# Self-attention: two blocks of output products issued earlier on TensorE

**Trace summary.** How to read it: one execution, slowest core, us unless ns; L and a number is a source line. 1 busy time by engine, 2 the same in 40 slices (tenths; PEclk the granted TensorE clock), 3 DMA queues, 4 the chain that set the end, 5 groups by cost and what they waited for, 6 DMA issues and landing times.

```text
span 1214.5 us, 20658 instructions
## 1 busy us (share of the span) xinstructions
PE 1131.9 (93%) x7220; PEld 710.7 (59%) x7220; DVE 841.9 (69%) x1605; ACT 572.9 (47%) x1472; POOL 527.6 (43%) x709
## 2 busy tenths in 40 slices
PE   7999999999987689999999999999999999999996
PEld 3555555555555445555554555454446788888885
DVE  5866866866845577765777578756767766766766
ACT  2641731732732436566566556655765333333331
POOL 5664654654634707730665046610001343343342
PEclk9999999999998889999999999999999999999999
DMA  9000000000102691266023721262103433333311
GB/s 346 21 10 1 10 9 1 10 9 1 50 1 53 130 169 36 51 110 116 14 60 74 109 47 51 66 91 43 42 15 98 131 110 113 105 116 112 103 62 44
DMA packets 59699, 83.22 MB, mean 69 GB/s; under 512 B 9832, under 2 KB 36906, under 8 KB 59476
## 3 DMA queue, kind: packets, MB, share of 16 engines
q1 hardware_dynamic: 35844, 65.34, 23.9%
q10 hardware_dynamic: 23760, 16.65, 4.6%
HBM read 70.70 MB, written 11.27 MB: 67 GB/s over the span
## 4 chain that ended last, share of the span: by engine, by line
PE 55%; DVE 8%; issue 3%; ACT 3%; POOL 1%; ACTq 0%; POOLq 0%; DVEq 0%
PE outs L1706 8%; PE wide L849 8%; PE wide L1561 7%; PE xscore L1684 6%; PE wide L1650 6%; PE wide L875 4%; DVE mx_part L1950 4%; PE outs L849 4%; PE xturn L849 4%; PE xscore L875 3%; ACT probs L2317 2%; DVE k_rest L1923 1%; PE xturn L1668 1%; PE xturn L1723 1%; PE xscore L1561 1%
## 5 line engine op out<-in xcount | busy, mean ns | idle before, releaser
L2317 ACT ACTIVATE probs<-xscore 128x512 f32<-128x512 f32 (+1 forms) x416 | 225.2, 596 | 102.9 <-PE xscore L1684 96.5
L1950 DVE TENSOR_REDUCE mx_part<-wide 128x1 f32<-128x448 f32 x384 | 214.7, 617 | 50.7 <-PE wide L1650 50.4
L1116 POOL TENSOR_TENSOR act_w<-prod,mix_w 128x512 f32<-128x512 f32 x66 | 107.0, 1622 | 183.8 <-DVE prod L1020 183.8
L1684 PE MATMUL xscore<-qTx,kTx 128*128 128x256 bf16 (+1 forms) x832 | 133.3, 276 | 12.1 <-ACT probs L2317 9.0
L1706 PE MATMUL outs<-probs,v 128*32 128x256 f32 (+2 forms) x1792 | 142.8, 393 | 0.1
L599 ACT ACTIVATE probs<-score,negm 128x128 f32<-128x128 f32 (+1 forms) x256 | 104.0, 419 | 61.2 <-DVE negm L394 53.1
L1650 PE MATMUL wide<-kTx,qT 128*128 128x448 bf16 (+1 forms) x512 | 122.4, 338 | 10.7 <-issue 6.9
L545 POOL TENSOR_TENSOR probs<-probs,rden 128x256 f32<-128x256 f32 (+1 forms) x128 | 103.7, 840 | 59.6 <-DVE rden L410 59.6
L516 POOL TENSOR_TENSOR y_sin<-hT,sin 128x256 f32<-128x256 f32 x80 | 93.8, 1193 | 70.3 <-DVE hT L437 69.3
L1684 PEld LDWEIGHTS xscore<-qTx,kTx 128*128 128x128 bf16 (+1 forms) x832 | 71.7, 99 | 73.3 <-ACT probs L2317 48.6
L849 PE MATMUL wide<-h_parts,w_parts 128*128 128x512 f32 x420 | 103.6, 394 | 0.4 <-DVE gated L1012 0.4
(11 more groups left out here) (212 smaller groups left out, 2044.4 us busy)
## 6 DMA issues: line engine op xcount, KB each, us to landing
mix_w<-mix_rows SPq DMA_DIRECT2D x66, 256.0 KB, 3.4
kTx<-key_parts SPq DMA_DIRECT2D x72, 200.1 KB
weights<-in_pairs SPq DMA_DIRECT2D x33, 384.0 KB, 3.1
key_parts<-k_parts ACTq DMA_DIRECT2D x24, 384.0 KB, 4.3
ctxT<-in_ctxT SPq DMA_DIRECT2D x4, 896.0 KB, 8.3
ctxT<-in_ctxT SPq DMA_DIRECT2D x4, 705.0 KB, 14.7
kTx<-key_parts SPq DMA_DIRECT2D x24, 96.0 KB
shared<-in_qkv_wT ACTq DMA_DIRECT2D x2, 1024.0 KB, 11.2
```

The costliest lines, as they stand in the source:

```text
L1116: self.nc.gpsimd.tensor_tensor(self.act_w[:, par, :], self.prod[:, par, :], self.mix[c][:, slot, :], ALU.mult)\
L1684: mm = nc.tensor.matmul(score[pair][0:n, e * T:(e + 1) * T], kT[:, g * GH + j, t * P:t * P + n], qT[:, g % 2, j, :], start=True, stop=True)
L1950: nc.vector.tensor_reduce(mx_part[:, q, e, c - 1:c] if c else mx[:, q, e, 0:1], max_bank(b, g, i)[:, 0:cols], AX_X, ALU.max).then_inc(mx_r ...
L2317: nc.scalar.activation(probs[0:n, m % 6, :, :].rearrange("p e t -> p (e t)"), score[pair][0:n, :], ACT.Exp).then_inc(exp_done, 1)
```

**Timings so far.**

- median of three: 1214.93 us
- profiled execution, its time and its span: 1216.25 us, 1214.5 us
- TensorE matmul, busy: 1131.9 us, 93%
- VectorE, busy: 841.9 us, 69%
- ScalarE, busy: 572.9 us, 47%
- GpSimd, busy: 527.6 us, 43%
- chain that ended last: TensorE, VectorE, issue, ScalarE: 55%, 8%, 3%, 3% of the span
- span of the self-attention: 0 to about 373 us

**Reference program.**

```python
qkv = x @ qkv_w.T + qkv_b                 # q: 32 heads, k and v: 8 groups
q, k = _apply_rope(q, cos, sin), _apply_rope(k, cos, sin)
logits = jnp.einsum('bqhmd,bkhd->bhmqk', q, k) * SM_SCALE
logits = jnp.where(mask, -jnp.inf, logits)
m = jnp.max(logits, axis=-1, keepdims=True)
e = jnp.exp(logits - m)
w = e / (jnp.sum(e, axis=-1, keepdims=True) + jnp.exp(s - m))
out = jnp.einsum('bhmqk,bkhd->bqhmd', w, v).reshape(Bv, Tv, N_HEADS * HEAD_DIM)
return out @ out_w.T + out_b
```

**Change tried.** In step 16 the output products of pair 0 for the first query tile are issued before the third pair's value products, not after the next projection; and the output products of pair 2 for the first tile are issued before the turning of the next sequence's first keys, not after it. All of it is in `batch` on TensorE.

```diff
                     if LAG < step < N_HALVES:
                         scores(b, step)
                     h = step - LAG
+                    if step == N_HALVES:
+                        project_out(b, 0, 0)
                     if h >= 4 and h % 4 == 0:
                         weigh_values(b, h // 4 - 1)
                     turn_probs(b, h)
                     if joined and step >= N_HALVES:
                         job(b + 1, step - N_HALVES)
                     if step in (N_HALVES, N_HALVES + 1):
-                        for q in range(QT):
+                        for q in range(1 if step == N_HALVES else 0, QT):
                             project_out(b, step - N_HALVES, q)
+                project_out(b, 2, 0)
                 if joined:
                     turn_qk(b + 1, 0)
-                project_out(b, 2, 0)
                 weigh_values(b, N_PAIR - 1)
```

**Outcome.** Faster: a run takes 0.88% less time than it did.

The kernel after takes 1204.16 us (median of four, 1202.97 to 1204.64) against 1214.92 us before, 10.76 us less; the ratio is 0.9912, with a 95% interval of 0.9900 to 0.9923.

A forecast was written before the change was run, and what follows sets the result against it. The prediction took TensorE as the engine the others wait for in self-attention; 5.5 us at the first hole plus 4.9 us at the second made 10.4 us, 1214.93 to 1204.5 us. It predicted 1204.8 us, between 1203.0 and 1210.0.

The forecast's parts named there:

- TensorE sets the pace there: Self-attention of each of four sequences: the other engines wait for TensorE, so shifts stay and add up to 10.4 us.
- The first place, 1.38 us four times: Before the third pair's value products: block fills the 1.38 us hole, value products start 0.5 us later; 5.5 us saved.
- The second place, 1.64 us three times: Before the next keys' turning: block fills the 1.64 us hole, turning starts 0.25 us later; 4.9 us saved.
- Nothing is given back: Where TensorE catches up with VectorE's rotated queries, already waiting 1.6 us in all, part of the saving may be lost.
- The way to a slower kernel: In self-attention VectorE sets the pace, holes reopen, only later starts remain: 1217.7 us; slower by over 0.2% had chance 0.03.

**Why the prediction was right.**

The main cause: in self-attention TensorE stood idle before two waits for VectorE's copies of the turned probabilities, with output products ready that the program placed behind the wait. The first place is ahead of the third pair's value products, in all four sequences; the second is ahead of the turning of the next sequence's first keys, in three. Moving one block of eight output products ahead of each wait gave 1.4 us four times and 1.7 us three times. Each move alone took 5.71 and 5.17 us off the self-attention, 10.88 in sum; both together took off 10.93 us, and the kernel went from 1214.92 to 1204.16 us. With the same blocks moved as well, but to places just behind the waits, the kernel took 1215.24 us against 1215.29 us of the kernel before.

**TensorE sets the pace there.** The prediction held that the other engines get their inputs from TensorE, so that a shift of it shifts them all. Right: with the first move alone TensorE came to the second wait 1.2 us sooner and still waited 1.63 us there (1.64 before), because the copy it waited for had moved by the same time (it began at 96.60 us before, at 95.43 with that move). A timeline shows such a case when the engine that is waited for was itself idle shortly before, waiting for TensorE. At the second place VectorE had waited 0.76 us for a projection of TensorE until 93.72 us; then it worked without a pause, the rotation of the keys first, and took up the copy only at 96.60 us, though the turning had ended at 93.52 + 0.82 = 94.34 us. By these rows TensorE sets when this hole comes, and VectorE's order of work how long it is; the second half is not shown by a run, as none had the copy ahead of the rotation.

The Trainium skill, TensorE: Matmul & The Clock Gate, section Step-by-step, says that only weight loads are pulled ahead and that the matmuls themselves stay in program order. The traces agree: in the kernel before, TensorE sat idle for 1.38 us before the value products although the operands of the output products further down had long been ready (their copy to SBUF ended at 56.08 + 1.08 = 57.16 us), and the same products, placed ahead, started at once (75.13 us, where the turning ahead of them began at 74.45).

**The first place, 1.38 us four times.** The prediction took the idle time of the row for the gain and checked that the exponentials whose bank the block overwrites had ended (74.98 us against 75.32). Right; measured 1.43 us each with this move alone, and none of the four waits of 1.38 us was left. Its detail that the value products start 0.5 us later was too much: it was 0.28 us.

**The second place, 1.64 us three times.** Right in kind, a little small in size: measured 1.72 us each with this move alone. The prediction had the key turning start 0.25 us later; from the projection ahead of it, it started at the same time as before (3.51 against 3.52 us).

**Why both sizes were small.** The same slip lies under both: the rows' own lengths were set against the rows' own idle times. Matmuls overlap, and a row of eight that shows 1.89 us takes only 1.72 us of a dense stream (from 82.11 to 83.83 us in the trace of after). The idle time that a row shows begins only when the last matmul has drained, so in the same way there is more room than it says: the projection ahead of the second hole, 1.88 us long from 94.17 us, could have been followed at 95.89 us (94.17 + 1.72, its start to start elsewhere), which makes the room up to 97.69 us 1.80 us and not 1.64. The block took 1.79 us there, from its start to the key turning's (94.41 to 96.20 us), so it just fitted and cost nothing. At the first place the room was 76.70 - (74.48 + 0.68) = 1.54 us, with 0.68 us from the turning's start to the block's (74.45 to 75.13 us), and the block took 76.95 - 75.13 = 1.82 us: 0.28 us too much, which is the later start. Over seven places this is 0.5 us: 10.4 us were forecast, 10.95 us arrived at the end of the stage.

The same section of TensorE: Matmul & The Clock Gate in the Trainium skill describes that the drain of one matmul overlaps the fill of the next. The trace agrees in kind: 0.16 to 0.17 us of the last matmul's row lie under the next row between projections, turnings of probabilities and output products. It is 0.10 us from the block to the key turning (94.41 + 1.89 - 96.20) and 0.06 us to value products (98.59 + 1.89 - 100.42).

**Nothing is given back.** The prediction left open that TensorE would wait longer for the rotated queries; that wait is 1.6 us in all, three times, before and after. The way to a slower kernel, VectorE as the pace-setter with every hole reopened further on, would have shown as a longer wait at the second place in the kernel with the first move alone, and did not.

**What to carry to other kernels.**

An engine with one stream in program order waits with ready work behind the wait. Look for rows with idle time whose releaser is a copy of this engine's own results, and for work further down whose inputs were done earlier; put it ahead of the wait, up to the size of the hole. With half of each block put there, self-attention lost 6.01 us instead of 10.93. Measure hole and block from start to start and not by the length of rows, and check in the timeline that the releaser's engine had itself waited, shortly before the hole, for the engine that is to be sped up. If it had not, the hole may only reopen.

**What was not expected of the hardware.**

The scatter between executions of one kernel, 0.8 to 3.4 us from the lowest to the highest, was larger than I would have thought beside a change of 11 us, and a part of it has a place. From the first matmul of the cross-attention to the first product of its probabilities with the values it took 65.58 us before (376.04 to 441.62), 64.78 after (365.09 to 429.87) and 63.75 with only the block ahead of the value products moved (370.60 to 434.35), with the same work. The mean granted clock of these stretches is nearly alike (0.86, 0.87 and 0.87), but it is low at different places. One row of the windows each, 60 to 70 us behind the start of the cross-attention, before and with that one move (columns: us; busy us and instructions of PE, PEld, DVE, ACT, POOL; granted clock, DMA share, GB/s):

```profile
436.04:446.04 10.00, 8.59 (x50) 4.05 (x51) 4.34 (x14) 3.59 (x7) 0.52 (x2) 0.54 1.06 186
```

```profile
430.60:440.60 10.00, 9.28 (x79) 3.96 (x77) 6.13 (x14) 5.43 (x10) 0.53 (x2) 0.83 1.07 161
```

At 0.54 TensorE is for nine tenths of the row at the lower of its levels of 1.2 and 2.4 GHz (0.54 = 0.5 x 0.92 + 1.0 x 0.08), at 0.83 for a third. In the ten us ahead of these rows it was busy 7.55 us before and 6.54 us with the one move, for the rest idle, at 0.95 and 1.00. The same work in the timelines, before and then with the one move:

```profile
441.62 1.08 PE L1706 MATMUL outs<-probs,v 128*32 128x256 f32 x8
...
444.24 1.08 PE L1706 MATMUL outs<-probs,v 128*32 128x256 f32 x8
...
448.63 0.64 PE L1706 MATMUL outs<-probs,v 128*32 128x256 f32 x8
```

```profile
434.35 0.88 PE L1708 MATMUL outs<-probs,v 128*32 128x256 f32 x8
...
436.03 0.64 PE L1708 MATMUL outs<-probs,v 128*32 128x256 f32 x8
...
439.96 0.64 PE L1708 MATMUL outs<-probs,v 128*32 128x256 f32 x8
```

A row of eight of these products shows 1.08 us at the lower level (granted clock 0.50 from 441.62 to 444.24 us) and 0.64 at the higher (1.00 from 446.62 us on), and from the first row to the last it is 7.01 us before and 5.61 with the one move. These 1.40 us are most of what the later stage, up to the experts, was shorter by (441.62 to 922.14, 480.52 us, against 434.35 to 913.01, 478.66 us: 1.86 us). A mean clock over the whole later stage hides it, as it is 1.00 in both. The 1.83 us of the stretch ahead of it are explained less well: 1.24 of them were there by the first of the wide products (376.04 to 416.51, 40.47 us, against 370.60 to 409.83, 39.23 us), 0.48 of these in a wait right ahead of those products (6.93 and 6.45 us) whose releaser the trace doesn't show. What decides how long the clock stays down within one execution was not found.

Together 1.83 and 1.86 us are why the profiled execution with the one move has a span of 1205.2 us, against 1214.5 before, which is 9.3 us less where the move itself explains 5.71; that execution took 1206.98 us, the kernel's median is 1208.61 us. The stretch up to the cross-attention is the better ruler for changes to the self-attention: in the kernel before the clock is 1.00 up to 373 us, and falls only while TensorE stands idle ahead of its first matmul there (0.61 from 373 to 376 us).
